# Attention and feed-forward on one core: keys and queries stacked in one set of transfers, weights and x loaded in parts, values laid apart in their own pair

**Profile.** One profiled execution on the slowest core, in us unless ns is written; L12 is line 12 of the kernel. 1 busy time (PEld: TensorE's weight loads), 2 busy tenths in 40 slices (PEclk: granted clock), 3 DMA queues, 4 the chain that ended last, 5 costly groups with the idle time before them and its releaser, 6 DMA issues.

```text
span 279.3 us, 7422 instructions
## 1 busy us (share of the span) xinstructions
PE 218.5 (78%) x2704; PEld 160.8 (58%) x2712; DVE 209.2 (75%) x567; ACT 167.1 (60%) x479; POOL 122.2 (44%) x123
## 2 busy tenths in 40 slices
PE   7858945994988969996897998777758769669963
PEld 7746733762765747764675776555525446446742
DVE  4423772797389886889979787587788999999970
ACT  1445751665577554874684785586743636639972
POOL 2801003011624454091481561271706554669893
PEclk9997995997799995999998899998997979979999
DMA  7783792052143243315214214304013010011111
GB/s 210 170 227 80 225 202 63 28 88 64 52 85 82 68 82 71 76 40 90 67 39 79 61 35 91 71 15 76 2 26 52 0 39 21 20 38 40 38 59 56
DMA packets 37667, 20.42 MB, mean 73 GB/s; under 512 B 12788, under 2 KB 37376, under 8 KB 37632
## 3 DMA queue, kind: packets, MB, share of 16 engines
q1 hardware_dynamic: 34560, 17.14, 27.1%
q10 hardware_dynamic: 3072, 2.82, 3.6%
HBM read 7.35 MB, written 2.10 MB: 34 GB/s over the span
## 4 chain that ended last, share of the span: by engine, by line
PE 24%; SPq 22%; DVE 16%; issue 15%; POOL 10%; DMA 8%; ACT 2%; ACTq 1%; POOLq 0%; DVEq 0%
SPq L254 12%; DMA VS<-full 6%; PE bank L1002 6%; SPq L284 5%; SPq L247 4%; PE bank L1264 3%; PE s_banks L1232 3%; DVE h_amax L937 3%; POOL VC L581 3%; DVE hrn L954 3%; DVE xn L821 2%; POOL onrm L607 2%; POOL lden L597 2%; DMA w_rows<-in_L_xattn_Wq 2%; PE s_banks L1230 2%
## 5 line engine op out<-in xcount | busy, mean ns | idle before, releaser
L407 ACT ACTIVATE p_late<-s_banks,negm 128x128 f32<-128x128 f32 x128 | 48.6, 380 | 47.1 <-DVE negm L759 47.1
L757 DVE TENSOR_REDUCE negm<-s_banks 128x2 f32<-128x256 f32 x64 | 26.9, 420 | 22.3 <-PE s_banks L1056 21.6
L1072 PE MATMUL bank<-ident_f,p_late 128*128 128x128 f32 x128 | 28.2, 303 | 18.5 <-DVE probT L767 17.1
L409 ACT ACTIVATE p_early<-s_banks,negm 128x64 f32<-128x64 f32 x128 | 42.4, 331 | 0.0
L658 POOL TENSOR_TENSOR hq<-hrn,h_mag 128x1024 bf16<-128x1024 f32 x16 | 30.6, 1911 | 24.9 <-DVE hrn L954 24.9
L767 DVE COPY probT<-bank 128x256 f32<-128x256 f32 x64 | 26.9, 420 | 13.9 <-PE bank L1076 13.9
L1002 PE MATMUL bank<-cT,wT 128*128 128x256 f32 x128 | 34.7, 420 | 0.0
L1072 PEld LDWEIGHTS bank<-ident_f,p_late 128*128 128x128 f32 x128 | 14.0, 148 | 30.1 <-issue 28.8
L1002 PEld LDWEIGHTS bank<-cT,wT 128*128 128x128 f32 x128 | 26.3, 216 | 3.5
L494 ACT ACTIVATE s_banks<-s_banks 128x512 f32<-128x512 f32 x32 | 17.9, 580 | 17.5 <-PE s_banks L1232 17.2
L1046 PE MATMUL s_banks<-mask_q,ident_b 128*128 128x128 bf16 x128 | 13.4, 231 | 18.4 <-POOL QC L571 10.8
(11 more groups left out here) (124 smaller groups left out, 530.5 us busy)
## 6 DMA issues: line engine op xcount, KB each, us to landing
oden<-oT SPq DMA_DIRECT2D x64, 64.0 KB
KS<-full SPq DMA_DIRECT2D x32, 64.0 KB, 2.4
VS<-full SPq DMA_DIRECT2D x64, 32.0 KB, 2.0
out<-full SPq DMA_DIRECT2D x16, 128.0 KB, 1.7
QS<-full SPq DMA_DIRECT2D x29, 64.0 KB, 2.9
X<-in_x ACTq DMA_DIRECT2D x1, 1536.0 KB, 7.8
cbuf<-in_ctx SPq DMA_DIRECT2D x6, 256.0 KB, 2.9
fc_rows<-in_L_ffn_w_fc SPq DMA_DIRECT2D x1, 1024.0 KB, 5.8
```

Source lines behind the costliest of these rows:

```text
L407: nc.scalar.activation(p_late[:, k // 2 % 2, g, :], s_banks[:, g, 0:P], ACT.Exp, bias=negm[:, k % 4, 0, u:u + 1])
L409: ins = nc.scalar.activation(p_early[:, k // 2 % 2, g, :], s_banks[:, g, P:P + HP], ACT.Exp, bias=negm[:, k % 4, 1, u:u + 1])
L757: V.tensor_reduce(negm[:, k % 4, 0, :], s_banks[:, g:g + 2, 0:P], axis=AX.X, op=ALU.max, negate=True)
L1072: ins = T.transpose(t_bank[:, u * P:(u + 1) * P], p_late[:, q % 2, 2 * half + u, :], ident_f[:, :])
```

**Timings so far.**

| what | value |
|---|---|
| median of 3 runs | 281.26 us (280.02 to 283.32) |
| the profiled execution | 281.1 us, its span 279.3 us |
| busy: TensorE, VectorE, ScalarE, GpSimd | 78%, 75%, 60%, 44% |
| chain of waits by engine | TensorE 24%, SyncE's issues 22%, VectorE 16%, GpSimd 10%, DMA 8% |
| chain of waits, the issues of the values' stacking alone | 12% |
| one such issue in the chain | 0.60 us |

**Reference program.**

```python
x = x + xattn(layernorm(x), ctx, ctx, Wq, bq, Wk, bk, Wv, bv, Wp, bp)   # causal softmax(q k / 4) v, then Wp
# q.reshape(B, 16 heads, Sq, 16): heads are cut out of the flat (token, feature) block
h = gelu(block_quant(layernorm(x)) @ block_quant(w_fc).T + b_fc)        # 256 -> 1024
x = x + block_quant(h) @ block_quant(w_proj).T + b_proj                 # 1024 -> 256
# block_quant: per 32 values one exponent from the largest magnitude, mantissas rounded to 3 bits
```

**Patch.** Keys and queries share one buffer (full_kq, KQ). Except for the first pair they are stacked together, 4 transfers a pair. The move-out of the attention output is split around them. GpSimd's normalisation is split in two, and values are laid apart between the halves, in the step of their own pair rather than at the end of the step before. The feed-forward weights come in 8 parts and the rest of x in three, issued in steps 0 to 2. VectorE's early copies swap their order, its weight slots move a little, and TensorE transposes the second half of the probabilities before it turns the values.

```diff
-        full = [sb(f"full{t}", [P, KC * PT]) for t in range(3)]
-        QS = [sb(f"QS{n}", [P, NJ // KC * P]) for n in range(2)]
-        KS = [sb(f"KS{n}", [P, NJ // KC * P]) for n in range(2)]
+        full_kq = sb("full_kq", [P, NG, 2, P])
+        full_v = sb("full_v", [P, KC * PT])
+        KQ = [sb(f"KQ{n}", [P, NJ // KC, 2, P]) for n in range(2)]
...
 # SyncE
-            def stack_rows(p, par, t):
-                to, arrived = ((KS, sm["k_stacked"]), (QS, sm["q_stacked"]))[t]
-                sp.wait_ge(sm["proj_copied"], 3 * p + t + 1)
+            def stack_rows(p, par):
+                sp.wait_ge(sm["proj_copied"], 3 * p + 2)
                 for g in range(NG):
-                    if p or t == 0 or g == NG - 1:
-                        sp.dma_start(to[par][32 * g:32 * g + HD, :], full[t][:, g * P:(g + 1) * P])\
-                          .then_inc(arrived, 16)
+                    sp.dma_start(KQ[par][32 * g:32 * g + HD, :, :, :].rearrange("p j t m -> p j (t m)"),
+                                 full_kq[:, g, :, :].rearrange("p t m -> p (t m)")).then_inc(sm["kq_stacked"], 16)
...
-            sp.dma_start(fc_rows[:, :, :], w_fc.rearrange("(a p) e -> p a e", p=P)).then_inc(sm["fc_in"], 16)
-            sp.dma_start(pj_rows[:, :, :], w_proj.rearrange("(a p) e -> p a e", p=P)).then_inc(sm["pj_in"], 16)
...
+            def wait_out(p):
+                sp.wait_ge(sm["o_copied"], 2 * p + 2)
+                if p:
+                    sp.wait_ge(sm["newton"], 3 * p - 1)      # before: onrm_done, p
             def step(i, par, first, last):
+                if not first:
+                    wait_out(i - 1)
+                    move_out(i - 1, range(2))
                 if not last:
                     if not first:
                         sp.wait_ge(sm["s_done"], NW * i)
-                    stack_rows(i + 1, 1 - par, 0)
+                        sp.wait_ge(sm["q_apart"], i)
+                    stack_rows(i + 1, 1 - par)
                 if not first:
-                    move_out(i - 1)
+                    move_out(i - 1, range(2, NG))
                 if not last:
                     if not first:
-                        sp.wait_ge(sm["q_apart"], i)
-                    stack_rows(i + 1, 1 - par, 1)
-                    if not first:
-                        sp.wait_ge(sm["v_done"], i)
+                        sp.wait_ge(sm["v_apart"], i)
                     stack_values(i + 1, 1 - par)
                 if i < NPAIR - 4:
                     load_ctx(i + 2, par)
+                if i < 2:
+                    load_part(3 * i)          # 256 KB each
+                    load_x(2 + i)             # 512 KB each
+                    load_part(3 * i + 1)
+                    load_part(3 * i + 2)
+                if i == 2:
+                    load_part(6)
+                    load_part(7)
...
 # ScalarE
-            act.dma_start(X[:, 4:B, :], x_v[:, 4:B, :]).then_inc(sm["x_in"], 16)
+            act.dma_start(X[:, 4:8, :], x_v[:, 4:8, :]).then_inc(sm["x2_in"], 16)
...
 # GpSimd
-            values_apart(0, 0)
...
             def step(i, par, first, last):
                 if i > 1:
-                    normalise(i - 2)
+                    normalise_a(i - 2)        # the two products with the reciprocal
                 if i > 2:
                     power2(i - 3)
+                values_apart(i, par)
+                if i > 1:
+                    normalise_b(i - 2)        # the correction, then onrm
...
                 if not last:
                     queries_apart(i + 1, 1 - par)
-                    values_apart(i + 1, 1 - par)
...
 # VectorE: in copy_early_even the copy of the odd groups (pe_moved) now comes ahead of the even ones (pe_copied)
-            EXPONENTS_AT = {(0, 3): 0, (1, 0): 1, (1, 1): 2, (1, 3): 3, (2, 1): 4, (2, 3): 5, (3, 3): 6, (4, 3): 7}
-            ROUNDED_AT = {(1, 0): 0, (1, 1): 1, (1, 2): 2, (2, 1): 3, (2, 2): 4, (3, 1): 5, (4, 1): 6, (5, 1): 7}
+            EXPONENTS_AT = {(1, 0): 0, (1, 1): 1, (1, 3): 2, (2, 0): 3, (2, 1): 4, (2, 3): 5, (3, 3): 6, (4, 3): 7}
+            ROUNDED_AT = {(1, 1): 0, (1, 2): 1, (2, 0): 2, (2, 1): 3, (2, 2): 4, (3, 1): 5, (4, 1): 6, (5, 1): 7}
...
 # TensorE
                 scores(i, 1, par)
                 transpose_probs(k)
+                transpose_probs(k + 1)
                 values(i, par)
-                transpose_probs(k + 1)
```

More of the change, by code:

```diff
@@ L136, in build_program @@
         hqT = [sb(f"hqT{n}", [P, HID // P, P], bf16) for n in range(2)]
-        res = [m[:, 0:E] for m in full[0:2]]
+        res = [full_kq[:, 2 * n, :, :].rearrange("p t m -> p (t m)") for n in range(2)]
         s_banks = es.enter_context(nc.psum_tensor("s_banks", [P, NG, 512], f32))
@@ L144, in build_program @@
         down_b, exp_b = bank[6], bank[7]
-        names = """x0_in x1_in x_in c0_in c1_in wq_in wk_in wv_in wp_in bias_in brow_in fc_in pj_in
+        names = """x0_in x1_in x2_in x3_in x4_in c0_in c1_in wq_in wk_in wv_in wp_in bias_in brow_in
+            part0_in part1_in part2_in part3_in part4_in part5_in part6_in part7_in
             iota v1_set qs_set warm perm_set row_cast col_cast row_bits wT_in wT_out wp_permuted b_parts b_moved ones_set
             bn1 ag1 eps1 pow1 xn_ready tx_done tx_copied tc_done tc_copied
-            proj_done proj_copied q_stacked k_stacked v_stacked q_apart v_apart bias_scaled
+            proj_done proj_copied q_stacked k_stacked kq_stacked v_stacked q_apart v_apart bias_scaled
             s_done max_done exp_done zero_set pt_done pt_copied pe_copied pe_moved av_done v_done v_copied
@@ L239, in _, with stack_first @@
                 sp.dma_start(b_rows[at // P:(at + w) // P, :], bb.rearrange("(r n) -> r n", n=P)).then_inc(sm["brow_in"], 16)
-            def stack_rows(p, par, t):
-                to, arrived = ((KS, sm["k_stacked"]), (QS, sm["q_stacked"]))[t]
-                sp.wait_ge(sm["proj_copied"], 3 * p + t + 1)
+            def stack_first(t, groups):
+                sp.wait_ge(sm["proj_copied"], t + 1)
+                for g in groups:
+                    sp.dma_start(KQ[0][32 * g:32 * g + HD, :, t, :], full_kq[:, g, t, :])\
+                      .then_inc(sm[("k_stacked", "q_stacked")[t]], 16)
+            def stack_rows(p, par):
+                sp.wait_ge(sm["proj_copied"], 3 * p + 2)
                 for g in range(NG):
-                    if p or t == 0 or g == NG - 1:
-                        sp.dma_start(to[par][32 * g:32 * g + HD, :], full[t][:, g * P:(g + 1) * P])\
-                          .then_inc(arrived, 16)
+                    sp.dma_start(KQ[par][32 * g:32 * g + HD, :, :, :].rearrange("p j t m -> p j (t m)"),
+                                 full_kq[:, g, :, :].rearrange("p t m -> p (t m)")).then_inc(sm["kq_stacked"], 16)
             def stack_values(p, par):
@@ L253, in stack_values @@
                 for n in range(2 * NG):
-                    sp.dma_start(VS[par][HD * n:HD * n + HD, :], full[2][:, n * 64:(n + 1) * 64])\
+                    sp.dma_start(VS[par][HD * n:HD * n + HD, :], full_v[:, n * 64:(n + 1) * 64])\
                       .then_inc(sm["v_stacked"], 16)
@@ L260, in load_ctx @@
                 sp.dma_start(cbuf[par][:, :, :], ctx_v[:, bass.ds(2 * p + 4, 2), :]).then_inc(sm[f"c{par}_in"], 16)
-            stack_rows(0, 0, 0)
+            stack_first(0, range(NG))
             sp.wait_ge(sm["qs_set"], 2)
-            stack_rows(0, 0, 1)
+            stack_first(1, [NG - 1])
             stack_values(0, 0)
@@ L272, in _, with load_part, load_x, move_out @@
                 sp.dma_start(bpart[32 * n:32 * n + 1, :], b_part[n][:, :]).then_inc(sm["b_moved"], 16)
-            sp.dma_start(fc_rows[:, :, :], w_fc.rearrange("(a p) e -> p a e", p=P)).then_inc(sm["fc_in"], 16)
-            sp.dma_start(pj_rows[:, :, :], w_proj.rearrange("(a p) e -> p a e", p=P)).then_inc(sm["pj_in"], 16)
[L276 to L281, removed]
+            def load_part(u):
+                n, q = divmod(u, 4)
+                if n == 0:
+                    sp.dma_start(fc_rows[:, 2 * q:2 * q + 2, :],
+                                 w_fc.rearrange("(a p) e -> p a e", p=P)[:, 2 * q:2 * q + 2, :])\
+                      .then_inc(sm[f"part{u}_in"], 16)
+                else:
+                    a, cols = q // 2, slice(512 * (q % 2), 512 * (q % 2) + 512)
+                    sp.dma_start(pj_rows[:, a, cols], w_proj.rearrange("(a p) e -> p a e", p=P)[:, a, cols])\
+                      .then_inc(sm[f"part{u}_in"], 16)
+            def load_x(n):
+                sp.dma_start(X[:, 4 * n:4 * n + 4, :], x_v[:, 4 * n:4 * n + 4, :]).then_inc(sm[f"x{n + 1}_in"], 16)
+            def move_out(p, groups):
+                for g in groups:
                     for n in range(2):
@@ L303, in step @@
                     load_ctx(i + 2, par)
+                if i < 2:
[6 more added lines that the diff above has]
+                    load_part(7)
             for i in range(NPAIR):
```

(59 more changed lines are left out.)

**Estimate beforehand.** In attention no engine is full; TensorE and VectorE hand score tiles back and forth, so a change pays where transfers hold that up. 281.3 - 5 - 2 - 1.5 gives about 272.8 us; predicted 273, range 267 to 280.

**Outcome.** The kernel now needs 5.2% less time.

The changed kernel took 267.55 us (264.47 to 270.44) against 280.64 us: ratio 0.948, 95% interval 0.934 to 0.961. Times are medians of all executions, while ratios compare the faster executions alone, so the two can differ by a per cent or so. So 13 us are saved where 8.5 were forecast.

The account below looks back on a forecast made before the run.

Parts of the forecast that it names:

- the stall at 38 to 46 us: TensorE's longest wait for laid-apart queries, during the whole weight loads: 7.2 us falls to about 2, 5 us saved.
- a shorter second wait: TensorE's other wait for the laid-apart queries: 3.6 us falls to about 1.5, 2 us saved.
- The failed step: Later pairs: GpSimd's earlier root halves VectorE's 3.4 us of waits, 1.5 us saved; SyncE's fewer issues count nothing.
- SyncE's four issues fewer a pair: SyncE's queue: fewer issues shorten a queue that has slack once the change is done; nothing counted.
- The way named for a slower kernel: Late keys or values cost TensorE about 2 us in six pairs, start's saving lost: near 288 us; slower 0.13.
- DMA traffic moved into pairs 1 and 2: Part of the slower case near 288 us: traffic moved into these pairs loses the saving at the start.

**Why the prediction was right in direction and too small.**

The main cause of the 13 us, shown: the loads of weights and x no longer collide with the second pair's stacking. With the loads moved alone (and VectorE's weight slots with them) the kernel took 272.0 us for 280.5, 8.5 of the 13 by medians; by ratios it is about half (0.976, against 0.948 and 0.954 for the whole change). The rest comes from GpSimd's order and SyncE's queue together, less a loss by TensorE's order.

The prediction began with the stall at 38 to 46 us, in which TensorE waits for the queries of pair 1 while the weights load whole. It named the place and the cause rightly. It took 7 us for this and a shorter second wait, leaving about 2 and 1.5 us of each. With the loads moved alone both waits, 10.8 us in all, have no row any more, and the first three pairs take 59.3 us for 69.2, so the term was 9.9. The shared transfers were not needed for it: with them, the changed kernel keeps 1.6 us of these waits in one trace and 2.9 in the other. The prediction also left out the granted clock: in the kernel before, TensorE is idle from 40 to 44 us and the clock is 0.50 in the next four microseconds; with the loads moved it is 1.00 throughout. This chip grants one of two levels, 1.2 and 2.4 GHz, and a stretch of 0.50 is the lower. By the Trainium skill, "TensorE: Matmul & The Clock Gate", Part 1, the throttled state is the default and activity releases it. By that rule an idle engine pays twice, and the trace agrees with its 0.83, 0.50 and 0.82 in a row. How much of the 9.9 us is the clock's, no run separates. The changed kernel keeps 6.3 of the 9.9 us, so that this comes near the 7 forecast is luck: the gain was larger, and another piece took part of it back. TensorE's new order (both transposes of the second quarter ahead of turning the values), for which the prediction counted nothing, is the likely cause of part of that: with the old order put back alone the kernel took 265.1 us for 267.6 (ratio 0.942, against 0.948 and 0.954), and its first three pairs 59.0 for 62.9.

The failed step is the next one. It allowed 1.5 us for GpSimd taking the root before it waits for stacked values, about half of the 3.4 us that VectorE waited for that root, and nothing for SyncE's queue. Pairs 3 to 7, where these two act, fell by 8.2 us, from 105.7 to 97.5. VectorE's own wait is the smallest part of what stands behind a late root. In the kernel before, pair 3, first VectorE's and then TensorE's instructions (start, us, what; in brackets the idle time ahead):

```profile
101.00 1.46 DVE L821 TENSOR_SCALAR xn<-X,mv,rs 128x256 f32<-128x256 f32 x2 [0.75 <-POOL rs L545]
...
104.91 0.66 PE L1072 MATMUL bank<-ident_f,p_late 128*128 128x128 f32 x2 [2.49 <-DVE probT L767]
...
105.79 3.62 PE L1002 MATMUL bank<-cT,wT 128*128 128x256 f32 x8
```

The same instructions in the changed kernel (its first trace):

```profile
96.69 1.54 DVE L862 TENSOR_SCALAR xn<-X,mv,rs 128x256 f32<-128x256 f32 x2
...
100.55 0.41 PE L1116 MATMUL bank<-ident_f,p_late 128*128 128x128 f32 x2 [1.30 <-DVE probT L808]
...
101.02 1.89 PE L1043 MATMUL bank<-cT,wT 128*128 128x256 f32 x8
```

Behind the wait of 0.75 us on VectorE, TensorE is idle for 2.49 us, for 1.30 without it, and the projection that follows takes 3.62 us at the low clock for 1.89. The row of the wait held 0.75 of roughly 3 us. That the wait brought on the low clock is read from this pair, not tried by itself. With GpSimd's old order put back alone, the changed kernel took 273.1 us for 267.6, pairs 3 to 7 took 103.8, and VectorE's waits for the root were 3.9 us again.

The old order has a second cost that the prediction did not count. VectorE's operation of 128x2 elements that feeds the root ran beside a GpSimd product in pairs 3 to 7 of the kernel before and took 4.5 us in these five pairs; in the changed kernel none runs beside it there, and it took 0.85. The rows give the shortest, median and longest time in ns, before and then changed:

```profile
L815 DVE TENSOR_SCALAR ve<-mv x8: 172/790/1132, 96.2 to 237.9; 128x2 f32<-128x2 f32 x8
...
L856 DVE TENSOR_SCALAR ve<-mv x8: 168/170/561, 91.4 to 225.6; 128x2 f32<-128x2 f32 x8
```

No run separates this from the wait for the root.

The other half of the failed step is that SyncE's four issues fewer a pair were counted as nothing, because the queue "has slack". Without SyncE's part (shared transfers, and half of the output sent early), GpSimd's order saves nothing in the whole: alone it took 280.1 us for 280.5 (ratio 1.005), and on top of the loads 271.2 for 272.0. In these traces it does shorten pairs 3 to 7, by 5.8 and by 3.4 us, and the time is lost again elsewhere: alone, 1.3 us in the first three pairs and 3.5 in the feed-forward part. With SyncE's part as well, at TensorE's old order, the kernel takes 265.1 us. Cutting the shared transfers in two takes it from there to 274.6 us (ratio 0.972 for 0.942), and sending the output in one piece behind them to 277.3 (0.989). With either, ScalarE waits 13 to 16 us for the output's transfers to land, for about 3 in the changed kernel. With the output in one piece TensorE waits 8.2 us behind that; with the transfers cut in two most of the loss lies in the first three pairs (68.3 us for 59.0), and that wait does not explain it. That the queue has no slack once keys wait for queries could have been read from the code: the output's transfers now stand behind them, and ScalarE's next copy waits for those.

The way named for a slower kernel, TensorE waiting 2 us a pair for late keys or values, did not come: the waits for the queries are 1.6 and 2.9 us in the two traces of the changed kernel. Its price of 288 us does not follow from its terms either: six waits of 2 us on top of 281.3 us, with only the 1.5 us saved, make about 292. DMA traffic moved into pairs 1 and 2 shows as 3.9 and 2.5 us of VectorE waiting for weight parts.

Left open: how TensorE's order costs time in the first pairs, why the transfers cut in two do, and why the feed-forward part ran longer (86.0 us for 82.5) in the trace with GpSimd's order alone.

**What to carry to other kernels.**

Price a wait by the engine that it idles at the end of the row of hand-overs, and look at the granted clock of the stretch behind it: here, in one pair, 0.75 us on VectorE stood for about 3. When transfers in one queue are reordered, list who waits for those that now stand later, for a piece that looks idle by itself (four issues fewer, an output sent early) can be what makes another piece pay. Pieces of a change should be tried alone and taken away alone: GpSimd's order was worth nothing alone, though it shortened the pairs that it was made for, and 5.5 us in company.

**What the runs showed of the hardware.**

A small VectorE operation can take up to a microsecond longer beside a GpSimd product. In the kernel with the loads in parts and GpSimd's new order, a scaling of 128x16 elements ran eight times. Six times it took 0.17 or 0.18 us; the two that ran beside a GpSimd product took 0.97 and 1.17. The longer one (GpSimd's row first, each from its own list):

```profile
104.28 1.27 POOL L617 TENSOR_TENSOR lden<-oden,rden 128x512 f32<-128x512 f32 x1 [1.18 <-ACT rden L443]
...
104.41 1.17 DVE L165 TENSOR_SCALAR w_mag<-w_exp 128x16 f32<-128x16 f32 x1
```

It ends as the product does (105.58 and 105.55 us). The 128x2 operation ahead of the root does the same: in the kernel before it took 0.95 to 1.13 us in four of pairs 3 to 7, beside a product, and with GpSimd's order alone changed 0.17 in all five. Not every operation is lengthened: the two aggregations just ahead of it took 0.18 and 0.15 us beside the same product in pair 3 of the kernel before. By the Trainium skill, "GPSIMD Engine Reference", section 1, GpSimd shares its SBUF interfaces with VectorE, with contention where a VectorE instruction is in a 2-port mode or has two SBUF inputs. The traces agree that the two contend; in which mode these operations ran, no row shows.
